# Two graph attention layers on eight cores: new orders of work, loads and banks, data waits last, and a split first load of weights

## The edit

The lists of all four engines are new: the same steps in another order, other banks for TensorE's steps, 11 instead of 18 `warm` and 19 instead of 12 `keep`. The queue's transfers stand in a new order, and the first load of q and k weights is two transfers with a semaphore each. In most steps the wait for the data now comes after the waits for places to be free. Cut to its core:

```diff
     "PE": [
-        ("keep", 0, 0), ("keep", 1, 1), ("keep", 2, 2), ("keep", 3, 3), ("warm", 0, 7), ("warm", 1, 7),
...
-        ("qk", 0, 6), ("qk", 1, 7), ("qk", 2, 0), ("qk", 3, 1), ("qk", 4, 2), ("qk", 5, 3), ("qk", 6, 4),
-        ("s", 0, 5, 6), ("s", 1, 0, 1), ("v", 0, 7), ("qk", 7, 2), ("qk", 8, 3), ("v", 1, 4), ("qk", 9, 5),
...
-        ("gate", 5, 4), ("sumsT", 4, 3), ("x1T", 7, 7), ("keep", 6, 0), ("keep", 7, 2), ("wb", 5, 6, 1, 0),
-        ("h", 7, 2), ("qwT", 6, 7), ("pv1", 5, 6), ("wb", 6, 1, 3, 2), ("sumsT", 5, 0), ("keep", 8, 7),
-        ("keep", 9, 5), ("qwT", 7, 6), ("gate", 6, 7), ("wb", 7, 5, 1, 6), ("pv1", 6, 3), ("keep", 10, 2),
-        ("keep", 11, 5), ("sumsT", 6, 2), ("pv1", 7, 5), ("sumsT", 7, 1), ("gate", 7, 3),
+        ("warm", 0, 7), ("warm", 1, 7), ("warm", 2, 7), ("warm", 3, 7), ("warm", 4, 7), ("warm", 5, 7),
+        ("warm", 6, 7), ("warm", 7, 7), ("warm", 8, 7), ("warm", 9, 7), ("warm", 10, 7), ("keep", 0, 0),
+        ("keep", 1, 1), ("keep", 2, 2), ("qk", 0, 3), ("keep", 3, 4), ("qk", 1, 5), ("qk", 2, 6), ("qk", 3, 7),
+        ("qk", 4, 0), ("qk", 5, 1), ("qk", 6, 2), ("s", 0, 3, 4), ("s", 1, 5, 6), ("v", 0, 7), ("v", 1, 0),
...
+        ("pv1", 4, 5), ("qwT", 5, 7), ("gate", 5, 4), ("x1T", 7, 1), ("sumsT", 4, 0), ("wb", 5, 5, 3, 6), ("h", 7, 7),
+        ("qwT", 6, 1), ("keep", 4, 5), ("pv1", 5, 5), ("wb", 6, 3, 1, 7), ("keep", 5, 6), ("keep", 6, 0),
+        ("keep", 7, 5), ("keep", 8, 2), ("sumsT", 5, 6), ("qwT", 7, 0), ("gate", 6, 5), ("keep", 9, 2),
+        ("wb", 7, 3, 0, 1), ("pv1", 6, 2), ("keep", 10, 7), ("keep", 11, 3), ("sumsT", 6, 7), ("keep", 12, 3),
+        ("pv1", 7, 2), ("keep", 13, 0), ("keep", 14, 3), ("keep", 15, 1), ("keep", 16, 6), ("sumsT", 7, 7),
+        ("keep", 17, 0), ("gate", 7, 3), ("keep", 18, 2),
     ],
     "DVE": [
-        ("wlo", 0), ("xlo", 0), ("wlo", 1), ("wlo", 2), ("xlo", 1), ("wlo", 3), ("wlo", 4), ("wlo", 5), ("wlo", 6),
+        ("xlo", 0), ("xlo", 1), ("wlo", 0), ("wlo", 1), ("wlo", 2), ("wlo", 3), ("wlo", 4), ("wlo", 5), ("wlo", 6),
...
             load_xT(0)
-            sp.dma_start(qk_stage[:, 0], wqk[0]).then_inc(s_qk_in[0], 16)
+            sp.dma_start(qk_stage[:, 0, 0], wqk[0, :, 0]).then_inc(s_qk_in[0], 16)
+            sp.dma_start(qk_stage[:, 0, 1], wqk[0, :, 1]).then_inc(s_k0_in, 16)
             sp.dma_start(qk_stage[:, 1], wqk[1]).then_inc(s_qk_in[1], 16)
+            sp.dma_start(qk_stage[:, 2], wqk[2]).then_inc(s_qk_in[2], 16)
             load_xT(1)
-            sp.dma_start(qk_stage[:, 2], wqk[2]).then_inc(s_qk_in[2], 16)
+            sp.dma_start(stage["v"], wts[0]).then_inc(s_w["v"], 16)
+            sp.dma_start(adj_in[:], adjn).then_inc(s_adj, 16)
             sp.dma_start(const[:], cst).then_inc(s_cst, 16)
-            sp.dma_start(stage["v"], wts[0]).then_inc(s_w["v"], 16)
+            load_x(0)
             sp.dma_start(bias_v[:], bv).then_inc(s_bv, 16)
...
                 elif name == "x1T":
+                    dst = take(name, k, own)
                     if not_seen(s_x1, k + 1):
                         te.wait_ge(s_x1, k + 1)
-                    dst = take(name, k, own)
...
                 elif name == "pTo":
+                    if not_seen(pe["pv0"], g - 1):
+                        act.wait_ge(pe["pv0"], g - 1)
                     if not_seen(pe["pT"], k + 1):
                         act.wait_ge(pe["pT"], k + 1)
-                    if not_seen(pe["pv0"], g - 1):
-                        act.wait_ge(pe["pv0"], g - 1)
```

More of the change, by code:

```diff
@@ L97 @@
[L97 to L101, removed]
@@ L112 @@
-        ("out", 5), ("out", 6),
+        ("xhi", 0), ("xhi", 1), ("whi", 0), ("whi", 1), ("whi", 2), ("whi", 3), ("qkout", 0), ("whi", 4), ("whi", 5),
+        ("qkout", 1), ("xhi", 2), ("qkout", 2), ("xhi", 3), ("whi", 6), ("qkout", 3), ("qkout", 4), ("qkout", 5),
+        ("neg", 0), ("exp", 0), ("xhi", 4), ("exp", 1), ("qkout", 6), ("xhi", 5), ("pTo", 0), ("pTo", 1), ("whi", 7),
+        ("qkout", 7), ("qkout", 8), ("whi", 8), ("qkout", 9), ("pTo", 2), ("qkout", 10), ("qkout", 11), ("pTo", 3),
@@ new lines @@
+        ("whi", 9), ("qkout", 12), ("chi", 0), ("exp", 2), ("chi", 1), ("xhi", 6), ("neg", 1), ("qkout", 13),
+        ("exp", 3), ("xhi", 7), ("qkout", 14), ("pTo", 4), ("qkout", 15), ("x1", 0), ("pTo", 5), ("x1hi", 0),
+        ("qkout", 16), ("qkout", 17), ("qkout", 18), ("chi", 2), ("x1", 1), ("hout", 0), ("exp", 4), ("x1hi", 1),
+        ("pTo", 6), ("qkout", 19), ("pqw", 0), ("qkout", 20), ("qwhi", 0), ("x1", 2), ("pTo", 7), ("qkout", 21),
+        ("hout", 1), ("qwTo", 0), ("hcopy", 0), ("hcopy", 1), ("x1hi", 2), ("chi", 3), ("exp", 5), ("pTo", 8),
@@ new lines @@
+        ("qkout", 22), ("pqw", 1), ("pTo", 9), ("hout", 2), ("gatet", 0), ("qwhi", 1), ("hcopy", 2), ("qkout", 23),
+        ("qwTo", 1), ("pqw", 2), ("qwhi", 2), ("sumsTo", 0), ("chi", 4), ("x1", 3), ("exp", 6), ("x1hi", 3),
+        ("pTo", 10), ("elu", 0), ("pTo", 11), ("qwTo", 2), ("exp", 7), ("hout", 3), ("x1", 4), ("hcopy", 3),
+        ("sumsTo", 1), ("pqw", 3), ("chi", 5), ("qwhi", 3), ("x1hi", 4), ("qwTo", 3), ("elu", 1), ("pTo", 12),
+        ("gatet", 1), ("hout", 4), ("hcopy", 4), ("pTo", 13), ("out", 0), ("chi", 6), ("sumsTo", 2), ("pTo", 14),
@@ new lines @@
+        ("pqw", 4), ("x1", 5), ("qwhi", 4), ("qwTo", 4), ("elu", 2), ("pTo", 15), ("x1hi", 5), ("sumsTo", 3),
+        ("x1", 6), ("hout", 5), ("gatet", 2), ("chi", 7), ("gatet", 3), ("x1hi", 6), ("hcopy", 5), ("elu", 3),
+        ("pqw", 5), ("qwhi", 5), ("gatet", 4), ("hout", 6), ("out", 1), ("sumsTo", 4), ("x1", 7), ("hcopy", 6),
+        ("qwTo", 5), ("x1hi", 7), ("gatet", 5), ("pqw", 6), ("qwhi", 6), ("elu", 4), ("out", 2), ("hout", 7),
+        ("qwTo", 6), ("hcopy", 7), ("sumsTo", 5), ("pqw", 7), ("qwhi", 7), ("out", 3), ("qwTo", 7), ("elu", 5),
@@ L143 @@
-        ("qwlo", 0), ("rstd0", 3), ("rows", 0), ("qwlo", 1), ("norm", 5), ("rows", 1), ("prod", 2), ("hb", 1),
-        ("x_res", 3), ("hb", 2), ("ex", 0), ("norm", 6), ("qwlo", 2), ("prod", 3), ("rstd0", 4), ("rows", 2),
-        ("hb", 3), ("norm", 7), ("qwlo", 3), ("ex", 1), ("rows", 3), ("prod", 4), ("rstd0", 5), ("rstd1", 0),
-        ("qwlo", 4), ("hb", 4), ("rows", 4), ("rstd0", 6), ("ex", 2), ("rstd1", 1), ("prod", 5), ("hb", 5), ("ex", 3),
-        ("rstd0", 7), ("qwlo", 5), ("prod", 6), ("rows", 5), ("hb", 6), ("ex", 4), ("qwlo", 6), ("prod", 7),
@@ L148 @@
-        ("rows", 6), ("rstd1", 2), ("qwlo", 7), ("hb", 7), ("rows", 7), ("rstd1", 3), ("ex", 5), ("rstd1", 4),
+        ("xlo", 2), ("xlo", 3), ("x_res", 0), ("consts", 0), ("norm", 0), ("xlo", 4), ("norm", 1), ("x_res", 1),
+        ("xlo", 5), ("clip", 0), ("heads", 0), ("clip", 1), ("x_res", 2), ("xlo", 6), ("norm", 2), ("x_res", 3),
+        ("rstd0", 0), ("xlo", 7), ("rstd0", 1), ("norm", 3), ("prod", 0), ("rstd0", 2), ("qwlo", 0), ("norm", 4),
+        ("rows", 0), ("hb", 0), ("prod", 1), ("hb", 1), ("prod", 2), ("qwlo", 1), ("rows", 1), ("hb", 2),
@@ L149 @@
+        ("rstd0", 3), ("norm", 5), ("qwlo", 2), ("ex", 0), ("rows", 2), ("norm", 6), ("prod", 3), ("rstd0", 4),
[4 rows of a table added]
         ("rstd1", 5), ("rstd1", 6), ("rstd1", 7),
@@ L286, in graph_layers @@
         s_qk_in = [sem(f"w_qk_loaded{j}") for j in range(PAIRS)]
+        s_k0_in = sem("w_k_loaded0")
         s_w = {n: sem(f"w_{n}_loaded") for n in ("v", "f", "h", "g")}
@@ L381, in w_part, with w_loaded @@
             return w[n][:, part] if j is None else w[n][:, part, :, j * P:(j + 1) * P]
+        def w_loaded(n, j):
+            return s_w[n] if j is None else s_k0_in if (n, j) == ("k", 0) else s_qk_in[j]
         def w_staged(n, j):
@@ L414, in _ @@
             sp.dma_start(stage["f"], wts[1]).then_inc(s_w["f"], 16)
-            load_x(0)
-            load_xT(2)
-            load_x(1)
-            sp.dma_start(gate_bias, hb).then_inc(s_hb, 16)
-            sp.dma_start(adjT_in[:], adjt).then_inc(s_adjT, 16)
-            load_xT(3)
             load_x(2)
+            if not_seen(s_wlo, PIECE["v", None]):
+                sp.wait_ge(s_wlo, PIECE["v", None])
+            sp.dma_start(stage["h"], wts[2]).then_inc(s_w["h"], 16)
+            load_x(3)
             if not_seen(s_wlo, PIECE["v", None] + 1):
@@ L424, in _ @@
             sp.dma_start(stage["g"], wts[3]).then_inc(s_w["g"], 16)
-            load_x(3)
-            if not_seen(s_wlo, PIECE["v", None]):
-                sp.wait_ge(s_wlo, PIECE["v", None])
-            sp.dma_start(stage["h"], wts[2]).then_inc(s_w["h"], 16)
+            sp.dma_start(adjT_in[:], adjt).then_inc(s_adjT, 16)
+            load_xT(3)
             for g in range(GRAPHS):
@@ L491, in step @@
                     t, i = divmod(k, 2 * PAIRS)
+                    dst = take(name, k, own)
+                    if not_seen(s_xlo[t], GROUP):
+                        te.wait_ge(s_xlo[t], GROUP)
                     if t == 0:
@@ L512, in step @@
                 elif name == "s":
+                    take(name, k, own)
```

(83 more changed lines are left out.)

95 lines of the change are left out of this document (23 added, 72 removed), and 66 rows, old and new, of the table ORDERS.

## The program it belongs to

```python
# first layer: 6 heads of 64
q, k, v = heads(x @ Wq + bq), heads(x @ Wk + bk), heads(x @ Wv + bv)
probs = softmax(q @ k.T / sqrt(64) + where(adj, 0, NEG))
x = layernorm(x + (probs @ v) @ Wf + bf)
# second layer: 12 heads of 32
h = x @ W                                  # per head
th = tanh(h)
attn = leaky_relu(th @ w_src + (th @ w_dst).T, 0.2)
attn = softmax(where(adj, attn, -999))
f = elu(attn @ h + b)
gate = sigmoid(x @ H_w.T + H_b)
x = layernorm(x + gate * f + (1 - gate) * x)
```

## The kernel as it stood

| what | value |
|---|---|
| time before, median of 3 runs | 157.92 us (157.01 to 169.7) |
| time of the profiled execution | 158.31 us |
| its span on the slowest core | 155.3 us (cores 153.2 to 155.3) |
| TensorE matmul busy | 135.7 us (87%) |
| VectorE busy | 105.6 us (68%) |
| ScalarE busy | 94.7 us (61%) |
| GpSimd busy | 81.8 us (53%) |
| chain by engine | PE 51%, DVE 14%, issue 11%, ACT 9%, POOL 6%, DMA 4% |
| HBM | 7.95 MB read, 1.57 MB written |

### One profiled run, no edit

How to read it: one execution, slowest core, us unless ns; L and a number is a source line. 1 busy time by engine, 2 the same in 40 slices (tenths; PEclk the granted TensorE clock), 3 DMA queues, 4 the chain that set the end, 5 groups by cost and what they waited for, 6 DMA issues and landing times.

```text
span 155.3 us, 4115 instructions; the slowest of 8 cores (153.2 to 155.3 us)
## 1 busy us (share of the span) xinstructions
PE 135.7 (87%) x1292; PEld 124.3 (80%) x1292; DVE 105.6 (68%) x264; ACT 94.7 (61%) x284; POOL 81.8 (53%) x115
## 2 busy tenths in 40 slices
PE   4969999989999989999999989899897984997700
PEld 4969999978999979999889969699696864786600
DVE  0064359155963487619598949898897798849991
ACT  3437838966979738885477865647145854343371
POOL 5204044981187567552984980765456859442061
PEclk9999988889999999999999999999999999569995
DMA  4999999600000000000000000001000010010024
GB/s 114 249 269 290 312 293 288 239 9 0 0 0 4 0 0 6 0 0 0 4 2 4 0 2 0 0 4 51 6 2 0 4 53 0 4 51 2 0 101 152
DMA packets 4052, 9.77 MB, mean 63 GB/s; under 512 B 448, under 2 KB 1984, under 8 KB 4032
## 3 DMA queue, kind: packets, MB, share of 16 engines
q1 hardware_dynamic: 4032, 9.52, 20.2%
HBM read 7.95 MB, written 1.57 MB: 61 GB/s over the span
## 4 chain that ended last, share of the span: by engine, by line
PE 51%; DVE 14%; issue 11%; ACT 9%; POOL 6%; DMA 4%; POOLq 1%; DVEq 1%; ACTq 0%; SPq 0%
PE banks L474 32%; PE banks L520 4%; DMA weights<-wqk 4%; DVE weights L971 3%; ACT probs L698 3%; PE banks L543 3%; PE banks L530 2%; POOL prod L1135 2%; PE banks L621 2%; PE banks L634 2%; PE banks L626 2%; DVE neg_max L902 2%; PE banks L604 1%; POOL exp_less_x L1178 1%; POOL w_rows L1166 1%
## 5 line engine op out<-in xcount | busy, mean ns | idle before, releaser
L971 DVE SCALAR_TENSOR_TENSOR weights<-banks,pqw,clip 128x128 f32<-128x128 f32 x96 | 26.2, 343 | 5.5 <-PE banks L604 5.1
L698 ACT ACTIVATE probs<-masked,neg_max 128x128 f32<-128x128 f32 x48 | 18.6, 390 | 1.7 <-DVE neg_max L902 1.6
L1122 POOL TENSOR_TENSOR probs<-probs,rden 128x768 f32<-128x768 f32 x8 | 11.8, 1470 | 13.0 <-DVE rden L909 11.9
L1135 POOL TENSOR_TENSOR prod<-th,const 128x768 f32<-128x768 f32 x8 | 14.7, 1835 | 5.4 <-ACT th L741 4.6
L474 PE MATMUL banks<-xT,w_q 128*128 128x256 f32 x108 | 15.4, 288 | 1.8 <-DVE xT L376 1.3
L474 PE MATMUL banks<-w_h,x1T 128*128 128x384 f32 x72 | 14.4, 344 | 2.2 <-DVE x1T L845 2.0
L474 PEld LDWEIGHTS banks<-xT,w_q 128*128 128x128 f32 x108 | 14.0, 195 | 2.4 <-issue 2.4
L474 PE MATMUL banks<-xT,w_k 128*128 128x256 f32 x108 | 15.2, 287 | 0.0
L474 PE MATMUL banks<-w_v,xT 128*128 128x384 f32 x72 | 15.0, 355 | 0.0
L474 PEld LDWEIGHTS banks<-w_h,x1T 128*128 128x128 f32 x72 | 12.1, 188 | 3.5 <-issue 3.5
L474 PE MATMUL banks<-w_g,x1T 128*128 128x384 f32 x72 | 14.9, 355 | 0.0
(11 more groups left out here) (114 smaller groups left out, 318.9 us busy)
## 6 DMA issues: line engine op xcount, KB each, us to landing
x_res<-xn SPq DMA_DIRECT2D x4, 384.0 KB, 8.7
y<-x_res SPq DMA_DIRECT2D x8, 192.0 KB, 1.9
weights<-wqk SPq DMA_DIRECT2D x3, 384.0 KB, 6.6
x_in<-xt SPq DMA_DIRECT2D x3, 384.0 KB, 8.0
w_stage<-wts SPq DMA_DIRECT2D x2, 576.0 KB, 11.1
weights<-wts SPq DMA_DIRECT2D x2, 576.0 KB, 9.1
const<-cst SPq DMA_DIRECT2D x1, 592.0 KB, 10.8
x_in<-xt SPq DMA_DIRECT2D x1, 387.0 KB, 3.5
```

The costliest lines, as they stand in the source:

```text
L698: last = act.activation(probs0[:, k % 2, b, j * P:(j + 1) * P], masked[:, k % 2, n, :], ACT.Exp, bias=neg_max[:, k % 2, n:n + 1], accum_ou ...
L971: last = dve.scalar_tensor_tensor(out=weights[:, g % 2, n, :], in0=src[:, i * P:(i + 1) * P], scalar=pqw[:, g % 2, 0, n:n + 1], in1=clip[: ...
L1122: pool.tensor_tensor(probs, probs, per_head(rden0[:], P), ALU.mult).then_inc(s_norm, 1)
L1135: pool.tensor_tensor(prod[:, :, :, 0:HD1], th[:].rearrange("p (h e) -> p h e", h=H1).unsqueeze(1).broadcast_to([P, 2, H1, HD1]), w_sd.rear ...
```

## Measured

The edit saved 4.3% of the run time.

| what | before | changed |
|---|---|---|
| time, undisturbed runs | 157.01 and 157.92 us | 150.93, 150.0, 151.25, 150.47 us (median 150.7) |
| ratio | | 0.957 (95% interval 0.948 to 0.965) |
| span of the profiled execution, slowest core | 155.3 us | 147.6 us |
| spans of its cores | 153.2 to 155.3 us | 146.1 to 147.6 us |
| TensorE busy | 135.7 us | 131.1 us |

The change is faster, by 4.3% on the ratio.

The account below looks back on a forecast made before the run. TensorE, waiting for data at first and then almost always busy, sets the end by its work and gaps. Terms sum to 5.5 us, 40 per cent expected lost: 157.9 - 3.3 = 154.6 us, range 151.4 to 158.0.

Parts of the forecast that it names:

- The start: First projection on TensorE: q's 192 KB landing alone, x's remainders done before, start near 7.5 us, about 3 us sooner.
- Forty per cent of the whole sum lost: Discount on the 5.5 us sum: an earlier start passes through only if later loads and first graphs' softmax move too.
- Filler matmuls in the last part: End of TensorE's list: fifteen fillers instead of six keep the clock up, 1.0 us on a projection plus half a microsecond.
- Waiting for the data last: Handovers between engines on the chain: at most some hundredths off each, together perhaps 1 us, a guess.
- The new order of the middle: Middle of the lists: named only in the strongest counter-case, adding gaps of its own, which with other causes gives 158 us.

## Review

### Why the prediction had the direction right and the size wrong

The main cause of the measured gain (157 to 150.7 us) is the new order of the steps with its banks. Put into the kernel before alone it took 152.57 us against 157.04 us, ratio 0.974, and with the old lists in the changed kernel the ratio was 0.982 (154.52 us) instead of 0.957. The second cause is the sequence of the waits: alone 154.58 us against 157.04 us, ratio 0.985. The two overlap, as both fill TensorE's idle time between 64 and 120 us, which was 2.81 us in before: the new waits alone leave 0.98 us of it, the new lists alone 0.37 us, both together with the old transfers none, and the changed kernel 0.43 us (each on the slowest core). In core spans (medians over cores and executions) the waits alone won 3.1 us, the lists alone 3.5 us, and both together 5.3 us. The new transfers add about 1.2 us of core span (148.1 to 146.9 us, medians), and only because the lists were changed with them: with the old lists and the new waits they made the span 0.75 us longer (151.05 to 151.8 us).

That the lists alone beat the waits alone by 2 us of time and by less than half a microsecond of median span is the slowest core's clock. With the waits alone five of eight cores still fell to a clock of 0.50 late in the kernel and took up to 152.8 us, with the lists alone none did and the slowest took 150.8 us.

The prediction was 154.6 us with a range of 151.4 to 158.0 us, and the median came out just below the range, at 150.7 us, though the interval of the ratio (0.948 to 0.965, which makes 149.7 to 152.4 us of 157.9 us) reaches into it. It gave 0.51 to faster by over 2%, and that came. The gain of 4.3% is twice the forecast one of 2.1%. Point by point:

- The start. It foresaw the first projection near 7.5 us, 3 us sooner, from q's weights landing alone and x's remainders done first. The first projection came at 7.56 us, 2.9 us sooner (median of the cores). But most of that was the order on VectorE and the smaller number of early fillers, not the split: with one transfer of 384 KB it still came at 8.05 us. That the number met 7.5 us is in part luck: its terms (5.6, 0.5 and 0.5 us) give 6.6 us and the hops, and on two cores the remainder of q's weights was ready at 6.34 and 6.82 us while TensorE was in its filler matmuls, which the sum left out, until the projection began at 7.75 and 7.78 us.
- Forty per cent of the whole sum lost because loads and softmax would not move along. Of 2.9 us of lead at the first projection, 2.0 us were left at 17 us, but at 38 us it was 2.9 us again, and it was not lost later. With only the head of VectorE's list changed in the kernel before (both remainders of x ahead of those of the weights) a lead of 0.6 us at 38 us was carried to the end unchanged, and the changed kernel with the old head of that list carried its lag of 3.9 us there too (3.8 us at the end). So the discount of 40 per cent on the whole sum was not borne out: a lead on TensorE shrank before 38 us, by 0.4 of 1.0 us in the one run, and counted whole after.
- Filler matmuls in the last part, 1.5 us for the clock. The clock came back, but not by the fillers, so this term failed in its cause. Left out, all fifteen, the kernel took 148.68 us at a ratio of 0.944 and no core fell to half clock before the matmuls ended. The half clock of before was real (3 of 8 cores in the profiled execution, whose spans were 154.9 to 155.3 us against 153.2 to 154.3 us on the others), about 1.2 us by the medians (155.2 against 154.0 us), but it is not the fillers that keep it away in the changed kernel. With only the waits changed five of eight cores still had it late in the kernel; with only the lists changed, or with the old lists, and so the old six late fillers, beside the new waits and transfers, none had.
- Waiting for the data last, perhaps 1 us, a guess. This term was mis-sized: 2.5 us alone, about 1.5 us on top of the other parts. The two handovers that were looked at each lost 0.06 to 0.07 us, and with only the waits changed "issue" went from 11% to 8% of the chain. At 0.06 us each, 2.5 us would be some forty handovers on the chain (an estimate; they were not counted). The Trainium skill, page "Perfetto Trace Analysis", section "Identifying Dependency Chains", says that an instruction that waits on several engines may have semaphore instructions with the further conditions put ahead of it. The trace agrees: in before two pieces of ScalarE's sequencer, 0.02 us each, stand between the matmuls and the tanh, one for each of its two waits, and with the data's wait last there is one.
- The new order of the middle. The prediction had no term for it and named it only as a danger, that "the reordered middle adds gaps of its own". That is the step that failed most, a term put at nothing: between 75 and 131 us the new lists alone won 3.2 us on before, and all of the change 3.9 us. The waits alone won 2.3 us there, so on top of the new waits and transfers the lists bring only 1.3 us in this part (3.9 against 2.6 us with the old lists). The profile could have told that there was something to win: TensorE idle for 2.15 us at 96 to 120 us and 1.9 us at 120 to 130 us, waiting for the attention weights of layer two, for x1T and for the copied sums.

What stays open: what keeps the clock from falling to one half late in the kernel, whether the fillers would do it in the kernel before, and which of the moved steps closed which gap. The lists were exchanged as a whole, except for VectorE's head, and the banks with them.

### What to carry to other kernels

Where one engine is busy for nearly the whole span, add up its idle time after the start-up and ask of every change to the order what it does to that sum: here 4 us were won between 75 and 131 us, by lists and waits together, against 2.9 us at the start. Where a step has several waits, put the one that is fulfilled last at the end; it saved 0.06 to 0.07 us at each of the two handovers looked at, and 1.5 to 2.5 us in 157 in all. A new order of transfers and the order of the work that uses them have to be changed together: with the new transfers the old head of one list cost 3.8 us.

### What the runs showed of the hardware

The granted clock of TensorE had three levels here: 1.00, 0.50 and 0.8125. The Trainium skill, page "TensorE: Matmul & The Clock Gate", section "Seeing it yourself", tells of a peak-current limit that takes a whole die to 13/16 once three of its cores run dense matmuls, and holds it while the load lasts. The level agrees, 13/16 being 0.8125. The rest agrees only in part, and the measurements decide. In the run without late fillers cores 4 to 7 had the level together for 11.6 to 11.8 us while cores 0 to 3 had none, but it ended at 27.0 to 27.9 us, before the densest stretch. In the changed kernel TensorE was busy for 32.00 of 32 us from 64 to 96 us (median of the eight cores) at a clock of 1.00 on all of them. And in the changed kernel with the old waits it was held by cores 0, 1, 4 and 5, two of each die, from about 16 us to 156 or 157 us. In one execution of the changed kernel with the old transfers cores 4 and 5 alone had a mean clock of 0.82 (161.9 and 162.3 us), the other six 0.98 to 0.99.

For the kernel it mattered where the level fell. Between 16 and 28 us TensorE was waiting for data part of the time (idle for 1.15 us of 12 at full clock), and in the run without late fillers the cores with 0.81 ended at 146.0 to 147.1 us, those without at 146.8 to 147.2 us. Held to the end, it made 161 us out of 148 to 150 us. The profiled execution of before had 12.3 to 15.1 us of it on all cores, which explains part of its larger busy time (135.7 against 131.1 us) but little of its time. The kernel before was run again on three chips. On two of them 70 of 112 cores had a mean clock of 0.985 or more, which leaves no room for it, and the median spans were 153.6 and 153.55 us; on the third only 2 of 136 cores had, and the median span was 154.1 us. If the chips are alike otherwise, the level cost the kernel before about 0.5 us at most (an estimate from these spans).
